# Decoder layer on one core: the self-attention heads open their bank of sums with a value product, and their maximum is split in three VectorE operations

### What is the reference?

```python
Q = (x @ Wq + bq).reshape(B, S, HEADS, HEAD_DIM).transpose(0, 2, 1, 3)   # S = 1024, HEADS = 16, HEAD_DIM = 8
K = x @ Wk + bk
V = x @ Wv + bv
scores = jnp.einsum('bhsd,btd->bhst', Q, K) * scale
attn = jax.nn.softmax(scores, axis=-1)
out = jnp.einsum('bhst,btd->bhsd', attn, V)
```

### Which lines change?

In the self heads the product of zeros is left out. The first value product of a head has `start=True` and so overwrites O where it writes; TensorE waits for ScalarE's copy of the sums as before. The cross heads keep their product of zeros. In the split, the high part is reduced from the maxima themselves, no longer from the first result; the intermediate rounded copy is left out, and the low part is a `tensor_tensor` subtraction in place of a reduction that adds. Two of its operations no longer wait for an earlier one; one wait remains between the two reductions and the subtraction, and one behind it.

```diff
-        fin = sb("fin", [P, QT, 2])
+        fin = sb("fin", [P, QT])
...
-                    dve.wait_ge(S("s_mx"), 4 * h + count)
+                    dve.wait_ge(S("s_mx"), 3 * h + count)
...
-                v.tensor_reduce(fin[:, :, 0], mxs[:, h % 2, :, :].rearrange("p c f -> p f c"), AX.X, ALU.max, negate=True) \
+                halves = mxs[:, h % 2, :, :].rearrange("p c (f t) -> p f t c", f=2)
+                v.tensor_reduce(fin[:, :].rearrange("p (f t) -> p f t", f=2), halves, AX.X, ALU.max, negate=True) \
                     .then_inc(S("s_mx"), 1)
-                known(1)
-                v.tensor_reduce(fin[:, :, 1].bitcast(F32R), fin[:, :, 0:1], AX.X, ALU.max, negate=True).then_inc(S("s_mx"), 1)
                 if h:
                     dve.wait_ge(S("s_mx_turned"), h)
-                v.tensor_reduce(mxh[:, :, 0, :], fin[:, :, 0:1].rearrange("p (f t) o -> p f t o", f=2), AX.X, ALU.max) \
-                    .then_inc(S("s_mx"), 1)
+                v.tensor_reduce(mxh[:, :, 0, :], halves, AX.X, ALU.max, negate=True).then_inc(S("s_mx"), 1)
                 known(2)
-                with nc.allow_low_precision(reason="the low part is a product operand, rounded as every operand is"):
-                    v.tensor_reduce(mxh[:, :, 1, :], fin[:, :, :].rearrange("p (f t) o -> p f t o", f=2), AX.X, ALU.add) \
-                        .then_inc(S("s_mx"), 1)
-                known(4)
+                v.tensor_tensor(mxh[:, :, 1, :], fin[:, :].rearrange("p (f t) -> p f t", f=2),
+                                mxh[:, :, 0, :].bitcast(F32), ALU.subtract).then_inc(S("s_mx"), 1)
+                known(3)
                 dve.sem_inc(S("s_mx_split"), 1)
...
-            def add_values(v, slot):
+            def add_values(v, slot, first=False):
                 for q in range(4):
                     mm = mmul(O[32 * q:32 * q + VW, 0:256], v, prob[:, slot, q * 256:(q + 1) * 256],
-                              start=False, stop=False, skip_group_check=True)
+                              start=first, stop=False, skip_group_check=True)
...
-                if b == 0:
-                    clear_o("s", g)
+                if b == 0 and g:
+                    pe.wait_ge(S("s_o_copied"), g)
                 pe.wait_ge(S("s_exp"), 2 * c + 2)
-                add_values(Vs[:, b, :], c % SLOTS).then_inc(S("s_pv"), 1)
+                add_values(Vs[:, b, :], c % SLOTS, b == 0).then_inc(S("s_pv"), 1)
```

### Where does the old version spend its time?

One profiled execution on the slowest core, in us unless ns is written; L12 is line 12 of the kernel. 1 busy time (PEld: TensorE's weight loads), 2 busy tenths in 40 slices (PEclk: granted clock), 3 DMA queues, 4 the chain that ended last, 5 costly groups with the idle time before them and its releaser, 6 DMA issues.

```text
span 505.4 us, 13819 instructions
## 1 busy us (share of the span) xinstructions
PE 482.0 (95%) x4122; PEld 197.3 (39%) x4122; DVE 419.7 (83%) x612; ACT 368.0 (73%) x718; POOL 209.5 (41%) x316
## 2 busy tenths in 40 slices
PE   7999999999999999987999999999999999999983
PEld 2433333333333344632344444444444444433641
DVE  5999999999999926668699989999899899831766
ACT  6358888888888875441678877877878887787263
POOL 4825755885469900132233323333233332320045
PEclk9899999999999999999799999999999999999997
DMA  4859864875453014524133110111111111010101
GB/s 116 350 147 305 280 219 166 298 259 194 167 173 137 12 54 123 161 62 121 42 71 81 41 40 26 40 37 30 38 32 40 40 40 40 27 40 22 43 1 45
DMA packets 21772, 52.58 MB, mean 104 GB/s; under 512 B 5021, under 2 KB 13375, under 8 KB 19649
## 3 DMA queue, kind: packets, MB, share of 16 engines
q1 hardware_dynamic: 18461, 22.46, 16.8%
q0 software_dynamic: 2304, 28.84, 15.4%
q10 hardware_dynamic: 932, 0.37, 0.3%
HBM read 42.10 MB, written 8.94 MB: 101 GB/s over the span
## 4 chain that ended last, share of the span: by engine, by line
PE 81%; DVE 9%; ACT 5%; issue 3%; DMA 1%; SPq 0%; DVEq 0%; POOL 0%; ACTq 0%; POOLq 0%
PE O L1321 32%; PE ST L1555 15%; PE RT L1527 10%; PE ST L1352 10%; PE RT L1338 5%; DVE mxs L786 3%; ACT prob L1102 2%; PE O L1292 1%; DVE mxc L937 1%; PE RT L1231 1%; ACT Vx L1180 1%; PE O L1317 1%; PE RT L1464 1%; ACT prob L1141 1%; PE RT L1679 1%
## 5 line engine op out<-in xcount | busy, mean ns | idle before, releaser
L937 DVE TENSOR_REDUCE mxc<-RT 128x1024 f32 (+1 forms) x192 | 196.1, 1045 | 23.4 <-PE RT L1527 18.9
L1141 ACT ACTIVATE prob<-ST 128x512 f32<-128x512 f32 x320 | 172.4, 596 | 38.7 <-PE ST L1555 36.8
L1102 ACT ACTIVATE prob<-ST 128x512 f32<-128x512 f32 x256 | 138.6, 597 | 24.7 <-PE ST L1352 14.1
L786 DVE TENSOR_REDUCE mxs<-RT 128x2 f32<-128x1024 f32 x128 | 152.7, 1224 | 2.8 <-PE RT L1338 0.6
L1527 PE MATMUL RT<-Kr,Qs 64*128 64x128 f32 (+1 forms) x512 | 121.8, 375 | 2.7 <-DVEq L924 1.2
L1555 PE MATMUL ST<-Qs,Kc 64*128 64x512 f32 x320 | 122.3, 458 | 2.0 <-DMA Qs<-qd_x 1.4
L1321 PE MATMUL O<-prob,vst 128*9 128x256 f32 x1280 | 100.3, 385 | 1.7 <-ACT prob L1141 1.3
L1338 PE MATMUL RT<-Kself,Qs 64*128 64x512 f32 x256 | 89.6, 454 | 1.8 <-DVE Kself L753 0.9
L1352 PE MATMUL ST<-Qs,Kself 64*128 64x512 f32 x256 | 91.2, 450 | 0.0
L1321 PE MATMUL O<-prob,Vs 128*9 128x256 f32 x1024 | 79.3, 381 | 1.5 <-ACT prob L1102 0.7
L1555 PEld LDWEIGHTS ST<-Qs,Kc 64*128 64x128 f32 x320 | 54.5, 187 | 61.2 <-issue 31.6
(11 more groups left out here) (232 smaller groups left out, 355.4 us busy)
## 6 DMA issues: line engine op xcount, KB each, us to landing
big<-in_mask POOLq DMA_DIRECT2D x16, 1760.0 KB, 7.3
big<-kd SPq DMA_DIRECT2D x66, 80.0 KB
od_s<-osb SPq DMA_DIRECT2D x14, 128.0 KB, 1.9
od_x<-osb SPq DMA_DIRECT2D x14, 128.0 KB, 1.8
Qs<-qd_s SPq DMA_DIRECT2D x12, 128.0 KB, 6.3
Qs<-qd_x SPq DMA_DIRECT2D x12, 128.0 KB, 3.8
qd_s<-Vx SPq DMA_DIRECT2D x2, 512.0 KB, 4.8
qd_x<-big SPq DMA_DIRECT2D x2, 512.0 KB, 4.5
```

Of the source, the lines that this page charges most:

```text
L786: v.tensor_reduce(mxs[:, h % 2, c2, :].rearrange("p (f t) -> p f t", f=2)[:, :, q], RT[r % 2][:, :].rearrange("p (f k) -> p f k", f=2), AX ...
L937: v.tensor_reduce(o, src, AX.X, ALU.max).then_inc(S("x_row_free"), 1)
L1102: nc.scalar.activation(prob[:, c % SLOTS, k * HALF:(k + 1) * HALF], ST[(2 * c + k) % 3][:, :], ACT.Exp) \
L1141: nc.scalar.activation(prob[:, b, (k % 2) * HALF:(k % 2 + 1) * HALF], ST[BANK[k]][:, :], ACT.Exp) \
```

### How long did it take before?

| What | Value |
|---|---|
| Time before, median of 3 runs | 508.35 us (505.09 to 509.07) |
| Span of the profiled execution | 505.4 us |
| PE busy (matmuls) | 482.0 us, 95% |
| DVE busy | 419.7 us, 83% |
| ACT busy | 368.0 us, 73% |
| Stretch of self heads 30 to 110 us | PE 79.00, DVE 78.28, ACT 70.45 of 80 us, granted clock 1.00 |
| One self head (start of its first value product to the next head's: 94.30, 104.65, 114.99) | 10.35 us |
| L1317, product of zeros | 32 times in all, 16 of them in self heads, 336 ns each |
| The four operations of the split | 170, 161, 150 and 169 ns, 16 times each |

### What did the forecast say?

It took each self head's start to hang on ScalarE's copy and exponential. 0.75 us over 15 heads plus 0.15 us for the first split, about 0.9 us off 508.35 us, led to 507.3 us, range 504.6 to 508.9 us.

### What happened to the run time?

The kernel now needs 1.2% more time.

The changed kernel takes 513.14 us as the median of 6 runs (511.41 to 521.11), against 507.73 us of before (505.09 to 509.07). The ratio is 1.0122, with a 95% interval of 1.0094 to 1.0150, so it is slower beyond doubt, by 5 to 6 us. The span of the profiled execution grew from 505.4 to 511.7 us.

What follows compares the result with a forecast made beforehand.

Steps and rivals of the forecast that it cites:

- the cost of the last operation of the split: In the self heads' split: operations follow each other at about 0.13 us; one fewer ends it 0.13 to 0.2 us sooner.
- the way to a slower end: In the split: reductions reading four dimensions could take 0.2 us longer, delaying the turn in each head, 511.5 us.
- The turn of the maximum: On TensorE, released by the split's end: can move by perhaps 0.05 us a head, 0.75 us over 15 heads.
- The product of zeros: On TensorE at a self head's start: lies inside the wait for ScalarE's exponential, so leaving it out counts 0.
- The faster case: In the self heads: if VectorE paces them, the whole 0.2 us come through, 3.2 us in all, about 505.2 us.
- The gains that the prediction counts: In the self heads: 0.75 us over 15 heads and 0.15 us from the first split, about 0.9 us together.

### Why was the prediction wrong?

The main cause of the measured outcome: the low part of the maximum was made by a `tensor_tensor` with both operands in SBUF, and this form waits while GpSimd runs an operation that reads SBUF. In the profile of the changed kernel it waited in 5 of 16 heads, 6.2 us together, and TensorE stood still behind it; 1.3 us more went with a granted clock of 0.50 behind the longest wait. With that one operation changed alone, from a `tensor_reduce` that adds to a `tensor_tensor` that adds, the kernel took 511.5 to 516.6 us in three runs (a fourth took 520.0 us) against 506.8 us, a ratio of 1.0192 with an interval of 1.0121 to 1.0262. The `tensor_reduce` in the same place took 0.17 us in all 16 heads of the kernel before, in 8 of them beside a GpSimd operation that reads.

- **The step that failed: the cost of the last operation of the split, which makes the high and the low part of the maximum, and with it the way to a slower end.** The prediction counted operations, took them as equal at about 0.13 us apart, and let one fewer end the split 0.13 to 0.2 us sooner. It never asked whether the operation in the new form has the 0.17 us of the old one beside a busy GpSimd. It has them in 11 heads; in 5 it takes 0.72 to 1.97 us. The page before showed GpSimd busy for eight to nine tenths of its time in several slices of the self heads, with `tensor_scalar` operations of 3,127 ns in mean. Its strongest slower case, 0.2 us in each head through the reading pattern of the reductions, named the wrong mechanism: the two new reductions take 0.17 and 0.16 us.
- **The turn of the maximum moves by 0.05 us, which is 0.75 us over 15 heads: right where no wait falls in.** With the new split alone, an undisturbed head took 10.29 us against 10.35 us before. A wait of 1.8 us in a single head is more than all of this gain.
- **The product of zeros lies inside TensorE's wait and counts 0: right that nothing is gained, off by a little in the other direction.** With the opening changed alone, a head took 10.39 us against 10.35 us, about 0.6 us over the self heads. The kernel's time was then 507.5 us against 506.8 us, a ratio of 1.0013 with an interval that holds 1. The first value product of a head comes 0.72 us behind the start of the exponential that it waits for, and 0.65 us behind it where the product of zeros stands ahead.
- **The faster case, in which VectorE paces the heads, a shorter split comes through whole and the time is 505.2 us: it did not come true.** With the new split alone an undisturbed head became 0.06 us shorter, and not the 0.11 us by which the split itself did (0.71 us before from its start to the next reduction, 94.09 to 94.80; 0.60 us after, 99.74 to 100.34).
- **The range, 504.6 to 508.9 us, and a chance of 4% for slower by over 1%**, rested on a duration that was measured on reductions alone; a `tensor_tensor` stood in no row of the split before. The gains that the prediction counts, 0.9 us off 508.35 us, give 507.45 us, and it states 507.3 us; this slip changes nothing here. A range around a sum is only as good as its least known term.

The parts add up, from the last operation of the first head's split to that of the last one, in the two profiles. Before, the stretch from 22.38 to 177.25 us is 154.87 us; after, 22.14 to 184.39 us is 162.25 us, 7.38 us more. The waits are 6.18 us, the extra behind the longest wait 1.26 us, and 0.04 us in each of 14 heads 0.56 us. That is 8.0 us. The remaining 0.6 us are parts of waits that the slack of TensorE covered: the wait of 0.55 us lengthened its head by only 0.39 us (110.41 to 121.19 is 10.78 us), and that of 1.05 us by 0.88 us (173.12 to 184.39). The first two heads took 21.77 us against 20.38 us before, 1.39 us more with a wait of 1.64 us in them.

### What carries over to other kernels?

Price a changed operation by its form and by what its neighbours do, not by its size: on a VectorE that shares a kernel with a busy GpSimd, a `tensor_tensor` on two SBUF operands can take the rest of GpSimd's operation, while a `tensor_reduce` over a pair of stored values gives the same sum in 0.17 us. Look at the minimum, median and maximum of an operation on the path, since a median of 169 ns hid executions of 1,968 ns, and check whether the long ones end with an operation on another engine. Cutting GpSimd's work into pieces shortens the single wait but makes waits more frequent; here the ratio fell from 1.0122 to 1.0079, with intervals that overlap.

### What did the runs show of the hardware that was not expected?

- The wait of VectorE is for the whole rest of GpSimd's operation: in the changed kernel the subtraction of 128x8 elements took up to 1.97 us and ended 0.02 to 0.03 us behind GpSimd, five times out of five. With the product of zeros put back, one took 3.47 us and ended 0.03 us behind a mask comparison of 3.13 us that had started 0.31 us after it; what held it before the comparison began stays open. A GpSimd memset that only writes did not hold it up (0.17 us beside the memset at 184.07).
- With GpSimd's operations cut into pieces of about 0.5 us, one waiting subtraction passed over two ends of pieces and got in after the last, while another got in after the piece that ran, though the next was queued.
- A stall on one engine was followed by a lower TensorE clock in two cases. Behind waits of 1.8 us (changed kernel) and 3.3 us (product of zeros put back) the granted clock was 0.50 for 3.4 and 6.8 us, and those heads were 1.3 and 2.5 us longer than the waits explain. Behind waits of 1.40 and 1.24 us, with the last operation alone changed, it stayed at 1.00 and the heads were no longer than the waits explain.
- The product of zeros that TensorE ran inside a wait cost nothing that shows: without it the kernel took 507.5 us against 506.8 us, and the value product behind it came 0.07 us later.
